# The issue order of four interleaved lanes laid out anew in a six-block transformer kernel

## What was changed

The five strings TENSOR_ORDER, SCALAR_ORDER, POOL_ORDER, VECTOR_ORDER and SYNC_ORDER, which say how the stages of the four lanes are interleaved, are replaced by others with the same items. Each lane's own order is as before on all engines but for where the items of other lanes stand between them; no instruction, buffer, wait or size is changed. Of the diff these are lines of the vector table (the first turn and the start of the second) and the whole of the queues' table.

In the vector table s00, s01, l00, l01, t00, t01 belong to the windowed attention, a6 and n1 to its sum and the next norm, qf to a13 (m10, m11, y1a, y1b) to the cross attention, n2 to a17 to the bias rows, n3 to a22b (m3a to m4b, y3a to y4b) to the attention with memory, n4 and acc to the sum over the sequences.

```diff
 VECTOR_ORDER = """
-0:s00 0:s01 0:l00 0:l01 1:s00 0:t00 1:s01 0:t01 1:l00 1:l01 2:s00 1:t00 2:s01 1:t01 2:l00 2:l01 2:t00 0:a6 0:n1 2:t01 3:s00
-0:qf 0:a7q 1:a6 3:s01 0:m10 1:n1 3:l00 3:l01 2:a6 0:m11 2:n1 1:qf 3:t00 1:a7q 3:t01 2:qf 0:y1a 1:m10 2:a7q 0:y1b 1:m11 3:a6
-0:a11 3:n1 2:m10 0:a13 1:y1a 0:n2 2:m11 1:y1b 0:rl 3:qf 0:rw 1:a11 3:a7q 0:a17 2:y1a 0:n3 1:a13 2:y1b 1:n2 0:a19 0:a19e
-2:a11 1:rl 3:m10 0:a20 1:rw 3:m11 0:mv 2:a13 0:m3a 1:a17 0:m3b 1:n3 2:n2 0:m4a 3:y1a 0:m4b 3:y1b 1:a19 2:rl 1:a19e 2:rw
-3:a11 1:a20 0:y3a 1:mv 0:y3b 1:m3a 2:a17 3:a13 0:a22a 1:m3b 2:n3 3:n2 1:m4a 0:y4a 1:m4b 0:y4b 2:a19 2:a19e 0:a22b 3:rl 2:a20
-1:y3a 0:n4 2:mv 1:y3b 3:rw 2:m3a 1:a22a 0:acc 3:a17 2:m3b 3:n3 0:s00 2:m4a 1:y4a 2:m4b 1:y4b 3:a19 0:s01 3:a19e 1:a22b 3:a20
-2:y3a 1:n4 3:mv 0:l00 2:y3b 3:m3a 1:acc 0:l01 2:a22a 3:m3b 0:t00 3:m4a 2:y4a 3:m4b 1:s00 2:y4b 0:t01 1:s01 2:a22b 3:y3a 2:n4
-1:l00 3:y3b 1:l01 0:a6 0:n1 3:a22a 2:acc 1:t00 2:s00 3:y4a 1:t01 0:qf 2:s01 3:y4b 0:a7q 2:l00 3:a22b 2:l01 3:n4 1:a6 0:m10
-1:n1 2:t00 0:m11 3:acc 2:t01 3:s00 1:qf 0:y1a 3:s01 1:a7q 0:y1b 3:l00 3:l01 2:a6 0:a11 1:m10 2:n1 3:t00 1:m11 0:a13 3:t01
...
+0:s00 0:s01 0:l00 0:l01 1:s00 0:t00 1:s01 0:t01 1:l00 2:s00 1:l01 2:s01 1:t00 2:l00 2:l01 1:t01 2:t00 0:a6 0:n1 2:t01 3:s00
+0:qf 3:s01 0:a7q 3:l00 3:l01 1:a6 0:m10 1:n1 3:t00 0:m11 1:qf 3:t01 1:a7q 2:a6 2:n1 0:y1a 1:m10 0:y1b 1:m11 0:a11 2:qf 0:a13
+2:a7q 0:n2 1:y1a 3:a6 3:n1 2:m10 0:rl 1:y1b 0:rw 3:qf 2:m11 1:a11 3:a7q 0:a17 1:a13 0:n3 1:n2 3:m10 2:y1a 0:a19 1:rl 0:a19e
+1:rw 2:y1b 0:a20 3:m11 2:a11 1:a17 0:mv 1:n3 2:a13 3:y1a 0:m3a 2:n2 3:y1b 0:m3b 1:a19 3:a11 2:rl 1:a19e 2:rw 0:m4a 1:a20
+3:a13 0:m4b 1:mv 2:a17 1:m3a 3:n2 2:n3 1:m3b 0:y3a 3:rl 3:rw 2:a19 1:m4a 2:a19e 1:m4b 2:a20 0:y3b 3:a17 2:mv 0:a22a 3:n3
+2:m3a 1:y3a 2:m3b 0:y4a 3:a19 2:m4a 3:a19e 2:m4b 3:a20 0:y4b 1:y3b 3:mv 0:a22b 1:a22a 3:m3a 0:n4 2:y3a 3:m3b 2:y3b 1:y4a
+3:m4a 2:a22a 0:acc 3:m4b 1:y4b 2:y4a 0:s00 1:a22b 2:y4b 1:n4 0:s01 2:a22b 3:y3a 2:n4 1:acc 0:l00 3:y3b 0:l01 1:s00 2:acc
+3:a22a 0:t00 1:s01 3:y4a 0:t01 2:s00 3:y4b 1:l00 1:l01 3:a22b 2:s01 3:n4 2:l00 2:l01 0:a6 1:t00 3:acc 2:t00 0:n1 1:t01 3:s00
+0:qf 2:t01 0:a7q 3:s01 3:l00 3:l01 1:a6 0:m10 1:n1 3:t00 0:m11 1:qf 3:t01 1:a7q 2:a6 2:n1 0:y1a 1:m10 0:y1b 1:m11 0:a11 2:qf
...
 SYNC_ORDER = """
-0:q 1:q 0:v 0:x 2:q 1:v 1:x 3:q 0:kT 2:v 2:x 3:v 1:kT 3:x 0:q 1:q 2:kT 2:q 3:kT 3:q 0:v 0:cT 0:sx 0:sn 0:x 1:v 1:cT 1:sx
-1:sn 1:x 2:v 2:cT 0:kT 2:sx 2:sn 2:x 0:q 3:v 1:kT 3:cT 3:sx 1:q 3:sn 3:x 2:kT 2:q 3:kT 3:q 0:v 0:cT 0:sx 0:sn 0:x 1:v 1:cT
-1:sx 1:sn 1:x 2:v 2:cT 0:kT 2:sx 2:sn 2:x 0:q 3:v 1:kT 3:cT 3:sx 1:q 3:sn 3:x 2:kT 2:q 3:kT 3:q 0:v 0:cT 0:sx 0:sn 0:x 1:v
-1:cT 1:sx 1:sn 1:x 2:v 2:cT 0:kT 2:sx 2:sn 2:x 3:v 1:kT 3:cT 3:sx 3:sn 3:x 2:kT 3:kT 0:cT 0:sx 0:sn 1:cT 1:sx 1:sn 2:cT 2:sx
-2:sn 3:cT 3:sx 3:sn
+0:q 0:v 1:q 0:x 2:q 1:v 3:q 0:kT 1:x 2:v 3:v 2:x 3:x 0:q 1:kT 1:q 2:kT 2:q 3:kT 3:q 0:v 0:cT 0:sx 0:sn 1:v 0:x 1:cT 2:v 1:sx
+2:cT 1:sn 1:x 2:sx 2:sn 2:x 3:v 0:kT 3:cT 3:sx 0:q 3:sn 3:x 1:kT 1:q 2:kT 2:q 3:kT 3:q 0:v 0:cT 0:sx 0:sn 1:v 0:x 1:cT 2:v
+1:sx 2:cT 1:sn 1:x 2:sx 2:sn 2:x 3:v 0:kT 3:cT 3:sx 0:q 3:sn 3:x 1:kT 1:q 2:kT 2:q 3:kT 3:q 0:v 0:cT 0:sx 0:sn 1:v 0:x 1:cT
+2:v 1:sx 2:cT 1:sn 1:x 2:sx 2:sn 2:x 3:v 0:kT 3:cT 3:sx 3:sn 3:x 1:kT 2:kT 3:kT 0:cT 0:sx 0:sn 1:cT 1:sx 1:sn 2:cT 2:sx 2:sn
+3:cT 3:sx 3:sn
```

More of the change, by code:

```diff
@@ L71 @@
 TENSOR_ORDER = """
[L72 to L99, removed]
@@ L100 @@
-1:R3 3:prj 0:pv4 1:U3a 2:pk3 3:tr2 1:U3b 2:mem 3:rl 0:tr4 2:S3a 0:mx1 1:pv3 3:rwT 0:mx2 3:eb 2:S3b 1:U4a 2:S4a 3:tr3 1:U4b
-3:qkv3 2:S4b 1:pv4 2:R3 3:pk3 2:U3a 3:mem 1:tr4 3:S3a 2:U3b 1:mx1 3:S3b 1:mx2 2:pv3 3:S4a 2:U4a 3:S4b 2:U4b 3:R3 3:U3a 2:pv4
-3:U3b 3:pv3 2:tr4 3:U4a 2:mx1 3:U4b 2:mx2 3:pv4 3:tr4 3:mx1 3:mx2
+0:S0a 0:S0b 1:S0a 0:T00 1:S0b 0:T01 2:S0a 0:W0a 0:W0b 2:S0b 1:T00 1:T01 2:T00 0:P0 2:T01 3:S0a 0:tr1 1:W0a 0:q1 1:W0b 3:S0b
+1:P0 0:pk1 2:W0a 0:S1a 3:T00 2:W0b 1:tr1 0:S1b 3:T01 1:q1 0:R1 2:P0 0:U1a 1:pk1 3:W0a 0:U1b 2:tr1 1:S1a 1:S1b 3:W0b 0:pv1
@@ new lines @@
+1:R1 2:q1 0:atr 1:U1a 0:prj 3:P0 2:pk1 0:tr2 1:U1b 2:S1a 0:rl 3:tr1 2:S1b 3:q1 1:pv1 0:rwT 0:eb 1:atr 2:R1 1:prj 3:pk1 2:U1a
+0:tr3 3:S1a 1:tr2 0:qkv3 1:rl 2:U1b 3:S1b 0:pk3 1:rwT 2:pv1 1:eb 3:R1 2:atr 0:mem 3:U1a 2:prj 1:tr3 0:S3a 3:U1b 1:qkv3 0:S3b
+2:tr2 3:pv1 2:rl 0:S4a 3:atr 3:prj 1:pk3 2:rwT 0:S4b 2:eb 1:mem 0:R3 1:S3a 0:U3a 1:S3b 3:tr2 2:tr3 3:rl 2:qkv3 1:S4a 3:rwT
+0:U3b 3:eb 1:S4b 2:pk3 1:R3 2:mem 0:pv3 1:U3a 2:S3a 0:U4a 3:tr3 2:S3b 3:qkv3 0:U4b 2:S4a 1:U3b 2:S4b 3:pk3 2:R3 3:mem 0:pv4
@@ new lines @@
+1:pv3 2:U3a 3:S3a 1:U4a 2:U3b 0:tr4 3:S3b 0:mx1 3:S4a 1:U4b 2:pv3 0:mx2 3:S4b 2:U4a 0:S0a 1:pv4 3:R3 2:U4b 3:U3a 0:S0b 2:pv4
+1:tr4 3:U3b 1:mx1 1:mx2 2:tr4 1:S0a 2:mx1 3:pv3 2:mx2 0:T00 1:S0b 3:U4a 0:T01 2:S0a 3:U4b 0:W0a 0:W0b 3:pv4 2:S0b 0:P0 3:tr4
+1:T00 3:mx1 2:T00 3:mx2 1:T01 3:S0a 0:tr1 1:W0a 0:q1 2:T01 1:W0b 3:S0b 1:P0 0:pk1 2:W0a 0:S1a 3:T00 2:W0b 1:tr1 0:S1b 3:T01
+1:q1 0:R1 2:P0 0:U1a 1:pk1 3:W0a 0:U1b 2:tr1 1:S1a 1:S1b 3:W0b 0:pv1 1:R1 2:q1 0:atr 1:U1a 0:prj 3:P0 2:pk1 0:tr2 1:U1b
+2:S1a 0:rl 3:tr1 2:S1b 3:q1 1:pv1 0:rwT 0:eb 1:atr 2:R1 1:prj 3:pk1 2:U1a 0:tr3 3:S1a 1:tr2 0:qkv3 1:rl 2:U1b 3:S1b 0:pk3
@@ new lines @@
+1:rwT 2:pv1 1:eb 3:R1 2:atr 0:mem 3:U1a 2:prj 1:tr3 0:S3a 3:U1b 1:qkv3 0:S3b 2:tr2 3:pv1 2:rl 0:S4a 3:atr 3:prj 1:pk3 2:rwT
+0:S4b 2:eb 1:mem 0:R3 1:S3a 0:U3a 1:S3b 3:tr2 2:tr3 3:rl 2:qkv3 1:S4a 3:rwT 0:U3b 3:eb 1:S4b 2:pk3 1:R3 2:mem 0:pv3 1:U3a
+2:S3a 0:U4a 3:tr3 2:S3b 3:qkv3 0:U4b 2:S4a 1:U3b 2:S4b 3:pk3 2:R3 3:mem 0:pv4 1:pv3 2:U3a 3:S3a 1:U4a 2:U3b 0:tr4 3:S3b
+0:mx1 3:S4a 1:U4b 2:pv3 0:mx2 3:S4b 2:U4a 0:S0a 1:pv4 3:R3 2:U4b 3:U3a 0:S0b 2:pv4 1:tr4 3:U3b 1:mx1 1:mx2 2:tr4 1:S0a 2:mx1
+3:pv3 2:mx2 0:T00 1:S0b 3:U4a 0:T01 2:S0a 3:U4b 0:W0a 0:W0b 3:pv4 2:S0b 0:P0 3:tr4 1:T00 3:mx1 2:T00 3:mx2 1:T01 3:S0a 0:tr1
@@ new lines @@
+1:W0a 0:q1 2:T01 1:W0b 3:S0b 1:P0 0:pk1 2:W0a 0:S1a 3:T00 2:W0b 1:tr1 0:S1b 3:T01 1:q1 0:R1 2:P0 0:U1a 1:pk1 3:W0a 0:U1b
+2:tr1 1:S1a 1:S1b 3:W0b 0:pv1 1:R1 2:q1 0:atr 1:U1a 0:prj 3:P0 2:pk1 0:tr2 1:U1b 2:S1a 0:rl 3:tr1 2:S1b 3:q1 1:pv1 0:rwT
+0:eb 1:atr 2:R1 1:prj 3:pk1 2:U1a 0:tr3 3:S1a 1:tr2 0:qkv3 1:rl 2:U1b 3:S1b 0:pk3 1:rwT 2:pv1 1:eb 3:R1 2:atr 0:mem 3:U1a
+2:prj 1:tr3 0:S3a 3:U1b 1:qkv3 0:S3b 2:tr2 3:pv1 2:rl 0:S4a 3:atr 3:prj 1:pk3 2:rwT 0:S4b 2:eb 1:mem 0:R3 1:S3a 0:U3a 1:S3b
+3:tr2 2:tr3 3:rl 2:qkv3 1:S4a 3:rwT 0:U3b 3:eb 1:S4b 2:pk3 1:R3 2:mem 0:pv3 1:U3a 2:S3a 0:U4a 3:tr3 2:S3b 3:qkv3 0:U4b 2:S4a
@@ new lines @@
+1:U3b 2:S4b 3:pk3 2:R3 3:mem 0:pv4 1:pv3 2:U3a 3:S3a 1:U4a 2:U3b 0:tr4 3:S3b 0:mx1 3:S4a 1:U4b 2:pv3 0:mx2 3:S4b 2:U4a 0:S0a
+1:pv4 3:R3 2:U4b 3:U3a 0:S0b 2:pv4 1:tr4 3:U3b 1:mx1 1:mx2 2:tr4 1:S0a 2:mx1 3:pv3 2:mx2 0:T00 1:S0b 3:U4a 0:T01 2:S0a 3:U4b
+0:W0a 0:W0b 3:pv4 2:S0b 0:P0 3:tr4 1:T00 3:mx1 2:T00 3:mx2 1:T01 3:S0a 0:tr1 1:W0a 0:q1 2:T01 1:W0b 3:S0b 1:P0 0:pk1 2:W0a
+0:S1a 3:T00 2:W0b 1:tr1 0:S1b 3:T01 1:q1 0:R1 2:P0 0:U1a 1:pk1 3:W0a 0:U1b 2:tr1 1:S1a 1:S1b 3:W0b 0:pv1 1:R1 2:q1 0:atr
+1:U1a 0:prj 3:P0 2:pk1 0:tr2 1:U1b 2:S1a 0:rl 3:tr1 2:S1b 3:q1 1:pv1 0:rwT 0:eb 1:atr 2:R1 1:prj 3:pk1 2:U1a 0:tr3 3:S1a
@@ new lines @@
+1:tr2 0:qkv3 1:rl 2:U1b 3:S1b 0:pk3 1:rwT 2:pv1 1:eb 3:R1 2:atr 0:mem 3:U1a 2:prj 1:tr3 0:S3a 3:U1b 1:qkv3 0:S3b 2:tr2 3:pv1
+2:rl 0:S4a 3:atr 3:prj 1:pk3 2:rwT 0:S4b 2:eb 1:mem 0:R3 1:S3a 0:U3a 1:S3b 3:tr2 2:tr3 3:rl 2:qkv3 1:S4a 3:rwT 0:U3b 3:eb
+1:S4b 2:pk3 1:R3 2:mem 0:pv3 1:U3a 2:S3a 0:U4a 3:tr3 2:S3b 3:qkv3 0:U4b 2:S4a 1:U3b 2:S4b 3:pk3 2:R3 3:mem 0:pv4 1:pv3 2:U3a
+3:S3a 1:U4a 2:U3b 0:tr4 3:S3b 0:mx1 3:S4a 1:U4b 2:pv3 0:mx2 3:S4b 2:U4a 3:R3 2:U4b 1:pv4 3:U3a 3:U3b 1:tr4 2:pv4 1:mx1 1:mx2
@@ L103 @@
+3:pv3 2:tr4 3:U4a 2:mx1 3:U4b 2:mx2 3:pv4 3:tr4 3:mx1 3:mx2
 """
 SCALAR_ORDER = """
[L105 to L129, removed]
+0:e00 0:e01 0:h00 1:e00 0:h01 1:e01 0:o00 2:e00 0:o01 1:h00 2:e01 1:h01 2:h00 2:h01 0:xT1 1:o00 3:e00 0:rq 1:o01 3:e01 0:qT1
@@ new lines @@
+2:o00 3:h00 2:o01 1:xT1 3:h01 1:rq 0:qR1 0:x1a 0:g1a 1:qT1 0:g1b 0:x1b 3:o00 2:xT1 3:o01 1:qR1 0:aT1 2:rq 1:x1a 1:g1a 2:qT1
+0:xT2 1:g1b 1:x1b 3:xT1 0:rle 3:rq 0:wt 1:aT1 2:qR1 3:qT1 2:x1a 0:xT3 2:g1a 1:xT2 0:sge 1:rle 2:g1b 2:x1b 0:qT3 1:wt 3:qR1
+2:aT1 3:x1a 3:g1a 1:xT3 3:g1b 3:x1b 2:xT2 1:sge 2:rle 3:aT1 1:qT3 2:wt 0:qR3 0:x3a 0:g3a 3:xT2 2:xT3 3:rle 2:sge 3:wt 0:g3b
+0:x3b 2:qT3 1:qR3 1:x3a 1:g3a 3:xT3 0:x4a 0:g4a 0:g4b 3:sge 0:x4b 1:g3b 1:x3b 3:qT3 2:qR3 2:x3a 2:g3a 1:x4a 2:g3b 0:xT4
+2:x3b 1:g4a 0:mo 1:g4b 1:x4b 2:x4a 2:g4a 3:qR3 2:g4b 2:x4b 3:x3a 3:g3a 0:e00 1:xT4 3:g3b 0:e01 1:mo 3:x3b 2:xT4 2:mo 0:h00
@@ new lines @@
+1:e00 3:x4a 3:g4a 0:h01 1:e01 3:g4b 3:x4b 0:o00 2:e00 0:o01 2:e01 3:xT4 1:h00 3:mo 2:h00 1:h01 0:xT1 1:o00 3:e00 0:rq 2:h01
+1:o01 3:e01 0:qT1 2:o00 3:h00 2:o01 1:xT1 3:h01 1:rq 0:qR1 0:x1a 0:g1a 1:qT1 0:g1b 0:x1b 3:o00 2:xT1 3:o01 1:qR1 0:aT1 2:rq
+1:x1a 1:g1a 2:qT1 0:xT2 1:g1b 1:x1b 3:xT1 0:rle 3:rq 0:wt 1:aT1 2:qR1 3:qT1 2:x1a 0:xT3 2:g1a 1:xT2 0:sge 1:rle 2:g1b 2:x1b
+0:qT3 1:wt 3:qR1 2:aT1 3:x1a 3:g1a 1:xT3 3:g1b 3:x1b 2:xT2 1:sge 2:rle 3:aT1 1:qT3 2:wt 0:qR3 0:x3a 0:g3a 3:xT2 2:xT3 3:rle
@@ new lines @@
```

(28 more changed lines are left out.)

41 lines of the change are left out of this document (21 added, 20 removed).

## The program it belongs to

```python
x = x + _L0_attn_ref(_layernorm(x), ...)   # 32 heads, 8 key heads, window 32, sinks
x = x + _L0_xattn_ref(_layernorm(x), ctx)  # 16 heads of 16 over the context, RMS norms
x = x + _L0_ffn_ref(_layernorm(x), ...)    # top 8 of 64 bias rows
x = x + _L1_attn_ref(_layernorm(x), ...)   # 4 x 8 heads of 8, and a linear memory
x = x + _L1_xattn_ref(_layernorm(x), ctx)  # retention; masked.sum(axis=0) over the sequences
x = x + _L1_ffn_ref(_layernorm(x), ...)    # 8 experts of 512, top 2
```

## Baseline

| what | value |
|---|---|
| median of 3 runs | 1556.64 us (1551.53 to 1557.58) |
| profiled execution, its time | 1552.99 us |
| its span in the trace | 1551.2 us |
| mean granted TensorE clock | 0.814 |
| PE (matmul) busy | 1158.1 us, 75% |
| DVE (VectorE) busy | 1064.4 us, 69% |
| ACT (ScalarE) busy | 614.1 us, 40% |
| POOL (GpSimd) busy | 476.9 us, 31% |

### One profiled run, no edit

The page is one execution under the profiler, slowest core; times in us unless marked ns, Lnnn a source line. Parts: engine busy times, 40 slices in busy tenths (PEclk is TensorE's granted clock), DMA queues, the critical chain, the costliest instruction groups (busy, mean ns, idle before and its releaser), DMA issues.

```text
span 1551.2 us, 28591 instructions
## 1 busy us (share of the span) xinstructions
PE 1158.1 (75%) x11110; PEld 802.3 (52%) x11110; DVE 1064.4 (69%) x2082; ACT 614.1 (40%) x964; POOL 476.9 (31%) x572
## 2 busy tenths in 40 slices
...
GB/s 264 34 114 152 198 99 207 109 226 286 334 261 58 25 39 100 103 66 19 46 76 97 96 6 49 49 44 11 1 15 21 264 205 118 86 43 59 60 58 38
DMA packets 133699, 160.42 MB, mean 103 GB/s; under 512 B 10880, under 2 KB 112320, under 8 KB 132096
## 3 DMA queue, kind: packets, MB, share of 16 engines
...
## 4 chain that ended last, share of the span: by engine, by line
DVE 32%; PE 31%; DMA 12%; issue 7%; POOL 5%; SPq 5%; ACT 4%; POOLq 0%; DVEq 0%; ACTq 0%
PE ps L1083 23%; DMA out<-ptf 9%; DVE st L1957 4%; SPq L1075 3%; DVE ptf L1970 3%; PE ps L1086 2%; PE ps L1294 2%; DVE st L1907 2%; DVE big L1910 2%; SPq L944 1%; POOL ptf L1666 1%; DVE bst L1893 1%; PE ps L1245 1%; POOL ptf L1667 1%; ACT big L1566 1%
## 5 line engine op out<-in xcount | busy, mean ns | idle before, releaser
L1697 POOL TENSOR_TENSOR rstd<-mv,eps 128x1 f32<-128x1 f32 x64 | 19.7, 308 | 431.0 <-DVE mv L1895 430.6
L1970 DVE TENSOR_TENSOR ptf<-big,ptf 128x1024 f16<-128x1024 f32 x96 | 116.8, 1217 | 16.3 <-ACT ptf L1568 12.0
L1566 ACT ACTIVATE big<-ps 128x1024 f32<-128x1024 f32 x96 | 98.4, 1026 | 55.9 <-PE ps L1083 49.1
L1957 DVE TENSOR_REDUCE st<-ps 128x8 f32<-128x1024 f32 x96 | 116.3, 1211 | 4.0 <-PE ps L1083 3.8
L1769 DVE TENSOR_TENSOR big<-ps,xT 128x1024 f32<-128x1024 f32 x80 | 93.7, 1216 | 33.3 <-PE ps L1083 27.2
L1568 ACT ACTIVATE ptf<-ps 128x1024 f16<-128x1024 f32 x96 | 98.3, 1024 | 22.4 <-PE ps L1083 22.1
L1726 POOL TENSOR_TENSOR big<-big,st 128x1024 f32<-128x1024 f32 x32 | 66.0, 2062 | 121.5 <-DVE st L1919 121.5
L883 POOL DMA_INDIRECT out<-ptf x39 | 60.7, 1557 | 135.1 <-DMA out<-ptf 114.1
L1666 POOL TENSOR_TENSOR ptf<-big 128x512 f32<-128x512 f32 x40 | 63.2, 1580 | 125.9 <-DVE big L1769 125.9
L1083 PE MATMUL ps<-experts,ptf 128*128 x312 | 100.8, 385 | 0.0
L831 DVE TENSOR_TENSOR vall<-vall,ps 128x512 f32<-128x512 f32 x39 | 26.9, 689 | 89.0 <-ACT vall L627 89.0
...
## 6 DMA issues: line engine op xcount, KB each, us to landing
...
```

The source lines that it names most:

```text
L1566: S(u, f(big[u][:, 0:1024], ps_all[u], ACT.Exp, scale=scale), f"x{n}{h}")
L1957: link(red(m_, ps_all[u].rearrange("p (a t) -> p a t", a=8), AX.X, ALU.max))
L1970: S(u, tt(pt_l[u][:, c], big[u][:, 0:1024], pt_h[u][:, c], ALU.subtract), f"y{n}{h}")
```

## Timing with the edit

The edit cost 1.2% of the run time.

The kernel became slower: 1575.08 us median of 4 runs (1573.93 to 1575.76) against 1556.95 us median of 4 runs, ratio 1.0123 with a 95% interval of 1.01 to 1.0147. The profiled execution took 1574.45 us, its span is 1572.7 us, and the number of instructions is the same, 28591.

The account below looks back on a forecast made before the run. No engine was taken as full in the middle part, with about 35 us of DVE idle per turn and the first turn bound by transfers. Gains of 10 us (steady turns) and 4 us (tail), 14 us in all, gave 1543 us, range 1515 to 1572.

Parts of the forecast that it names:

- The first turn, bound by transfers, gives nothing.: First turn of the middle part: transfers hold it, DMA share 0.98 and 0.82 from 300 to 500, so no gain.
- 3 to 4 us back in each steady turn.: Three steady turns of the middle part: about a tenth of 35 us idle per turn comes back, 10 us in all.
- the lanes run closer together: Middle part: lane 0 starts its next turn with about 20 items of the old left instead of nearly 50.
- The way to the other side: Middle part: PE-heavy stages adjoin, clock 0.65 lasts longer, turn grows 5 us or more, about 1572 us; slower by over 0.5%: 0.25.
- A shorter tail.: End of the middle part: of 13 us DVE idle in the last 40 us, about 4 us come back.

## Afterwards

### Why the prediction was wrong

Forecast were 1543 us, faster by about one per cent, with a range of 1515 to 1572. Measured were 1575.08, slower by 1.2% and outside the range.

**The main cause** is one pair of items in the queues' table. In the first turn the load of lane 2's x was moved behind the stage that loads v for lane 3, and that stage also issues ten clearing transfers of 1950 KB, which keep SyncE from issuing anything else for 54 us. Lane 2's x was issued at 431.40 us, not at 372.35, GpSimd waited 49.5 us for it (it had waited 29.1 us for lane 3's x before), and PE stood still for 41.84 us, as its next stage waits on the semaphore of the same load. With the pair put back in the new tables the kernel took 1562.0 us. With the pair swapped in the old tables alone it took 1579.9. With the clearing moved out of the first turn the old tables took 1525.2 and the new 1524.7 us. So the clearing costs the old tables 1555.4 - 1525.2 = 30.2 us and the new 1575.1 - 1524.7 = 50.4 us. The 20 us between these are as much as the whole loss: it comes of the new order together with the clearing, and not of either alone. The pair by itself is 13 us of it. By place, in the traces, the first turn lost 11.3 us, the two turns after it 8.0 and the last 2.0. With the clearing late in both, the later losses are the same, 8.1 and 2.2 us, but the new tables finish the first turn 6.1 us sooner and the last part, for a reason not found, takes 3 us less. So the late load undid a first turn that the new tables run faster, and left the losses behind it unpaid.

**"The first turn, bound by transfers, gives nothing."** This is the step that failed: a term put at nothing, which measured 11.3 us of loss. It was read right that transfers held the first turn (DMA share 0.98 from 300 to 400 us), but that was taken to mean that the tables couldn't move it. A share of busy DMA says that transfers run, not that those transfers are the ones waited for. From about 380 to 430 us the ten transfers issued were scratch rows that no lane needs, and the order of the queues' table decides which small load stands behind them. The item `3:v` had to be looked up in the code, where it carries the clearing, and the table's first line compared item by item: `2:x 3:v` became `3:v 2:x`.

**"3 to 4 us back in each steady turn."** This term failed too, and is wrong in sign: 10 us of gain were forecast for the three turns behind the first, and 8.0 us of loss measured over two of them. The turn grew from 201.4 to 204.0 and 204.7 us. Idle time of DVE in a turn didn't fall in any way that counts: 201.4 - 166.4 = 35.0 before, 204.0 - 169.7 = 34.3 after. It was the work that grew: DVE's busy time by 3.2 us, PE's matmuls from 163.9 to between 168.3 and 170.7 us with the mean granted clock down from 0.80 to between 0.73 and 0.75. How much of the turn's 3 us is the clock's and how much DVE's was not tried. The step behind the term, that the lanes run closer together, is seen: in the vector table lane 0 starts its next turn with 15 items of the old one left, where it was 31. The forecast counted about 20 and nearly 50, which did not enter its sum.

**The way to the other side** that the forecast named (closer lanes, a lower clock for longer, a turn longer by 5 us or more) named a thing that is seen, at about half the size: 8.0 us over two turns, with the granted clock down. Its 1572 us lie 3 us from the measured time, but that nearness is luck, as it knew nothing of the first turn, where 11.3 us were lost. With the clearing out of the way the longer turns are paid back elsewhere, and the two sets of tables differ by 0.5 us in time.

**"A shorter tail."** In the last turn the lanes do end closer together, with sums over the sequences from 1195.1 to 1226.8 us, 32 us apart, against 1151.1 to 1205.5, 54 us apart. But about 4 us of gain were forecast, and from lane 3's attention to the last sum the last turn took 129.5 us against 127.4 (with the clearing late 129.6 against 127.4). Ending together is no gain in itself, when the last lane takes as long.
